# Self attention on all 128 rows: where in a step the copies of queries and keys, and the single results, are placed

**Trace summary.** How to read it: one execution, slowest core, us unless ns; L and a number is a source line. 1 busy time by engine, 2 the same in 40 slices (tenths; PEclk the granted TensorE clock), 3 DMA queues, 4 the chain that set the end, 5 groups by cost and what they waited for, 6 DMA issues and landing times.

```text
span 1305.2 us, 14347 instructions
## 1 busy us (share of the span) xinstructions
PE 990.8 (76%) x5226; PEld 555.1 (43%) x5226; DVE 605.6 (46%) x1598; ACT 460.1 (35%) x783; POOL 203.9 (16%) x200
## 2 busy tenths in 40 slices
PE   5787859977767739579888876786787788788892
PEld 2343436643333427447533333333443443435662
DVE  4345745464544423463343346455555455453531
ACT  2333324423222201123142334455545455553331
POOL 1000234233211110341110011001001001100222
PEclk7889879997767659877897898898978889898986
DMA  9300012313600011200100000000000000000112
GB/s 299 118 1 1 11 55 72 85 45 115 191 18 5 4 37 43 54 16 1 38 2 1 1 1 0 1 1 1 1 1 1 1 1 7 11 18 15 56 55 63
DMA packets 46285, 47.09 MB, mean 36 GB/s; under 512 B 5542, under 2 KB 36286, under 8 KB 45833
## 3 DMA queue, kind: packets, MB, share of 16 engines
q1 hardware_dynamic: 42120, 38.20, 9.4%
q0 software_dynamic: 4096, 7.99, 2.0%
HBM read 28.59 MB, written 17.83 MB: 36 GB/s over the span
## 4 chain that ended last, share of the span: by engine, by line
PE 57%; DVE 19%; ACT 8%; issue 7%; POOL 4%; DMA 3%; SPq 1%; POOLq 0%; DVEq 0%; ACTq 0%
PE PS L179 50%; DVE KB L1635 3%; DVE SR L2034 3%; ACT KB L1420 3%; PE PS L638 3%; DVE st L1526 1%; POOL RB L2327 1%; POOL OT L2243 1%; DVE Ht L1539 1%; PE PS L1109 1%; ACT PT L1441 1%; DVE OT L1678 1%; SPq L2369 1%; DMA QB<-SR 1%; POOL d L2317 1%
## 5 line engine op out<-in xcount | busy, mean ns | idle before, releaser
L2034 DVE TENSOR_REDUCE SR<-PS 128x2 fp32r<-128x1024 f32 x128 | 154.5, 1221 | 126.4 <-PE PS L179 125.4
L1277 ACT ACTIVATE PT<-PS 77x512 f32<-77x512 f32 x192 | 98.0, 590 | 178.3 <-PE PS L179 178.3
L179 PE MATMUL PS<-CX 32*77 32x512 f32 (+2 forms) x896 | 129.6, 595 | 18.8 <-DVE OT L1678 7.5
L1441 ACT ACTIVATE PT<-PS 128x1024 f32<-128x1024 f32 x103 | 104.9, 1028 | 98.6 <-PE PS L179 98.6
L2226 POOL TENSOR_TENSOR ve<-ve,nh 128x4 f32<-128x4 f32 x40 | 41.6, 1039 | 545.6 <-DVE ve L1534 545.5
L179 PE MATMUL PS<-QB,KB 128*128 128x512 f32 x256 | 96.3, 463 | 18.2 <-DVE SR L2034 10.0
L179 PE MATMUL PS<-KB,QB 128*128 128x512 f32 x256 | 101.0, 483 | 6.4 <-ACT KB L1420 3.4
L1635 DVE TENSOR_REDUCE KB<-PS 128x16 fp32r<-128x1232 f32 x48 | 69.1, 1439 | 69.1 <-PE PS L179 69.1
L179 PE MATMUL PS<-PT,RB 128*32 128x512 f32 x412 | 79.3, 699 | 23.4 <-ACT PT L1441 14.6
L179 PE MATMUL PS<-RA,RB 128*128 x152 | 85.4, 646 | 10.1 <-issue 3.8
L179 PEld LDWEIGHTS PS<-CX 32*128 32x128 f32 (+1 forms) x896 | 47.7, 194 | 66.2 <-issue 21.7
(11 more groups left out here) (281 smaller groups left out, 1549.0 us busy)
## 6 DMA issues: line engine op xcount, KB each, us to landing
RB<-d SPq DMA_DIRECT2D x16, 256.0 KB, 2.9
o<-CX SPq DMA_DIRECT2D x10, 256.0 KB, 2.4
RA<-in_l_w SPq DMA_DIRECT2D x1, 2304.0 KB, 11.2
d<-OT SPq DMA_DIRECT2D x2, 1024.0 KB, 6.5
RB<-in_l_w SPq DMA_DIRECT2D x1, 2048.0 KB, 8.7
RA<-in_l_w SPq DMA_DIRECT2D x1, 2048.0 KB, 15.5
d<-OT SPq DMA_DIRECT2D x2, 960.0 KB, 10.6
o<-PT SPq DMA_DIRECT2D x6, 256.0 KB, 2.3
```

Source lines behind the costliest of these rows:

```text
L179: return e.matmul(o, l, r, start=first, stop=last, skip_group_check=True)
L1277: e.activation(slot[s][0:NK, :], PS[0:NK, 4 + j, :], ACT.Exp, bias=0.0, scale=a.scale).then_inc(*expd(i, r, j))
L1441: e.activation(exps[p].rearrange("p (a n) -> p a n", a=2), PS[:, k:k + 2, :], ACT.Exp, bias=0.0, scale=a4.scale).then_inc(*expd("s", s, c, ...
L2034: e.tensor_reduce(o, PS[:, k:k + 2, :], AX, ALU.max).then_inc(*rmax("s", s, t, p2))
```

**Old kernel.**

- time, median of 3: 1294.96 us
- profiled execution: its own time / its span: 1306.95 us / 1305.2 us
- PE busy in the span: 990.8 us (76%)
- DVE, ACT busy: 605.6 us (46%), 460.1 us (35%)
- 784 to 1170 us (self attention): PE, DVE, ACT busy: 298.44, 202.39, 196.04 of 386 us
- 784 to 1170 us: granted clock of TensorE: 0.87
- chain that ended last, whole span: PE, DVE, ACT: 57%, 19%, 8%

**Computes.**

```python
hn = _layernorm(x, ln1_g, ln1_b)
q = (hn @ wq + bq).reshape(b, s, NH, D).transpose(0, 2, 1, 3)      # NH = 16, D = 8
k = (hn @ wk + bk).reshape(b, s, NH, D).transpose(0, 2, 1, 3)
v = (hn @ wv + bv).reshape(b, s, NH, D).transpose(0, 2, 1, 3)
scores = jnp.einsum('bhqd,bhkd->bhqk', q, k) / jnp.sqrt(jnp.float32(D))
attn = jax.nn.softmax(scores, axis=-1)
o = jnp.einsum('bhqk,bhkd->bhqd', attn, v)
o = o.transpose(0, 2, 1, 3).reshape(b, s, h)
x = x + (o @ wo + bo)
hn2 = _layernorm(x, ln2_g, ln2_b).reshape(-1, h)
logits = hn2 @ gate_w + gate_b                                     # gate of the experts behind it
```

**Modification.** The queries' and the keys' matmuls stay two parts of `first`, but the queries' copy on ScalarE becomes a part behind the queries' matmul, and the four copies of the keys, which were one part with one signal at their end, become four parts with a signal each. `first` has seven places (0.4 to 0.73) where it had two (0.45, 0.5). The places of `tail4` (normalising and projecting the outputs of a batch), `self_norms` (norm and projections of the next batch) and `route3` are moved, so that their single results fall before 0.52 or behind 0.76; the end of `self_norms` (the keys' split) passes into the next step. No instruction's shape or number changes.

```diff
--- before.py
+++ after.py
@@ -960,7 +960,7 @@
                     w.wait_ge(*qsplit.at("n", b, n))
                     mm(e, PS[:, k, :], SELm[:, 2 * n, g, :], N[0], True, False)
                     mm(e, PS[:, k, :], SELm[:, 2 * n + 1, g, :], N[1], False, True).then_inc(*(kproj if n else projected)("s", s))
-                    yield
+                    yield from idle(5 if n else 2)
 
             def second(s):
                 Q, K = QS[s % 3], KS[s % 3]
@@ -1410,17 +1410,17 @@
                     yield
 
             def first(s):
+                yield
                 w.wait_ge(*projected.at("s", s))
                 w.wait_ge(*qs_free(s))
                 e.activation(QS[s % 3], PS[:, banks.of(qact, "s", s), :], ACT.Copy).then_inc(*qact("s", s))
-                yield
+                yield from idle(2)
                 w.wait_ge(*kproj.at("s", s))
                 w.wait_ge(*ks_free(s))
                 for n in range(4):
-                    m = e.activation(KS[s % 3][n], PS[:, banks.of(kact, "s", s), :], ACT.Identity, bias=msk[:, 46 + n:47 + n],
-                                     scale=msk[:, 42 + n:43 + n])
-                m.then_inc(*kact("s", s))
-                yield
+                    e.activation(KS[s % 3][n], PS[:, banks.of(kact, "s", s), :], ACT.Identity, bias=msk[:, 46 + n:47 + n],
+                                 scale=msk[:, 42 + n:43 + n]).then_inc(*kact("s", s))
+                    yield
 
             def second(s):
                 yield from idle(8)
@@ -2006,7 +2006,7 @@
                 w.wait_ge(*pe2.at(15, "o"))
                 yield from layernorm(Xb[b], Yb[b], par, ("y", b), resid.at(20 + b), (None, 0))
                 yield from layernorm(Yb[b], Hv[par], par, ("s", b), normed.at("y", b), turned.at("s", b - 2) if b >= 2 else turned.at(22 + b))
-                yield from idle(3)
+                yield from idle(2)
                 vv = V4[par].rearrange("p (c h k) -> p c h k", c=4, h=16)
                 bv = bias[:, 896:1024].rearrange("p (h c) -> p h c", c=8)
                 w.wait_ge(*vproj.at("s", b))
@@ -2022,7 +2023,7 @@
                     yield
 
             def first(s):
-                yield from idle(2)
+                yield from idle(7)
 
             def second(s):
                 w.wait_ge(*(mxT.at("s", s - 2) if s >= 2 else scored.at(23, 3, 3)))
@@ -2662,7 +2663,7 @@
                 b, g = i // 4, i % 4
                 streams = []
                 if i < 16:
-                    streams.append((first(i), [0.45, 0.5]))
+                    streams.append((first(i), [0.4, 0.45, 0.5, 0.55, 0.61, 0.67, 0.73]))
                 if 1 <= i <= 16:
                     streams.append((second(i - 1), [0.01 + 0.122 * n for n in range(8)]))
                 if 2 <= i <= 17:
@@ -2676,12 +2677,15 @@
                 if i == 0:
                     streams.append((tail(23), 36))
                 if i >= 7 and g == 3:
-                    streams.append((tail4((i - 7) // 4), [0.1, 0.16, 0.22, 0.28, 0.43, 0.57, 0.7]))
+                    streams.append((tail4((i - 7) // 4), [0.16, 0.21, 0.26, 0.31, 0.36, 0.78, 0.84]))
                 if g == 2 and b < 3:
-                    streams.append((self_norms(b + 1), [0.02, 0.1, 0.12, 0.2, 0.22, 0.3, 0.32, 0.4, 0.55, 0.56, 0.67, 0.75, 0.83]))
+                    norms = self_norms(b + 1)
+                    streams.append((islice(norms, 12), [0.02, 0.1, 0.12, 0.2, 0.22, 0.3, 0.32, 0.4, 0.76, 0.8, 0.84, 0.9]))
+                if g == 3 and b < 3:
+                    streams.append((norms, [0.01, 0.1, 0.15, 0.2]))
                 if i in (8, 12, 16):
-                    streams.append((route3((i - 8) // 4), [0.02, 0.1, 0.12, 0.2, 0.32, 0.33, 0.45, 0.46, 0.49, 0.51, 0.53, 0.56, 0.59,
-                                                           0.62, 0.78, 0.79, 0.8, 0.92, 0.95]))
+                    streams.append((route3((i - 8) // 4), [0.0, 0.03, 0.06, 0.1, 0.14, 0.15, 0.28, 0.29, 0.32, 0.36, 0.4, 0.44, 0.48,
+                                                           0.52, 0.78, 0.79, 0.8, 0.92, 0.95]))
                 if i == 14:
                     streams.append((place3(0), 20))
                 weave(*streams)
```

**Outcome.** Faster: a run takes 3.1% less time than it did.

After the change the kernel takes 1254.08 us (median of 10 runs, 1248.42 to 1257.8), beside 1294.05 us for the kernel before in the same rounds (1288.51 to 1305.76). The ratio is 0.9693, with a 95% interval of 0.9663 to 0.9723: 40 us, or 3.1%, faster. The profiled execution took 1257.46 us (span 1255.7 us); that of the kernel before is from the slow end of its runs, 13 us over the median, so the two traces differ by more than the medians do.

The account below looks back on a forecast made before the run. The prediction took TensorE, with about 88 us of idle time, to bound the stage. Its terms, 20 + 9 + 5 - 9 = 25 us of gain, put the likeliest time at 1270 us, between 1248 and 1296 us.

Parts of the forecast that it names:

- What bounds the stage: TensorE, by its idle time: From 784 to 1170 us TensorE is busy 298.44 of 386 us; its about 88 us of idle time can be won.
- Split into single copies, the block no longer starves TensorE: Four key copies, 2.79 us as one block on ScalarE's chain, split to about 0.7 us each between exponentials, stop starving TensorE.
- 1.5 us net in each of 13 steps, 20 us: About 13 of 16 key-copy blocks lie in the chain, each losing 1.5 us net of waits passed to VectorE: 20 us.
- 9 us from the norms, their parts spread and moved: Serial norms passage of ScalarE and VectorE, 912.10 to 918.35 us, three times; spreading its parts gives 3 us each, 9 us.
- 5 us back from the clock, 9 us off for denser work: Less time at lower clock adds 5 us; longer-held bank, exponentials up to 0.7 us later and denser work take 9 us.
- The other side: 1310 us, if single results wait for the bank that the projected keys hold longer: Bank of projected keys read over a quarter step; single results there make TensorE wait 3 us in 16 steps: 1310 us.

**Why the prediction was right in direction and too small.**

The measured time, 1254.08 us, lies in the range of 1248 to 1296 us. The likeliest value, 1270 us, was 16 us too high: the forecast was a gain of 25 us and the measured one is 40 us. The main reason given for the gain, that the copies are split, was wrong. That the time came out in the range owes something to luck: the prediction saw that exponentials stand behind the copies, but looked for the gain in the copies' length. The places chosen for the four copies all lie behind the one exponential that matters, and that is what worked.

Some words for what follows. The stage runs in steps; a plain step has only the four parts of attention, the others also hold norms (the next batch's norm and projections), tails (a finished batch's outputs) or routing. A stand is a time in which TensorE waits. The single bank is the one PSUM bank that all single results share: projected queries and keys, norms, tails, routing.

**Main cause.** ScalarE takes its instructions in the program's order, and before the change the four copies of the keys (2.79 us together) stood ahead of an exponential whose result TensorE needs for its next product. The chain of a plain step before shows it (start us, length us, what; KB the copies, OT a copy of the outputs, PT the exponential):

```profile
859.45 2.79 ACT KB L1420 x4
862.23 0.49 ACT OT L1450
862.72 0.92 ACT PT L1441
863.64 0.14 issue
863.78 3.10 PE PS L179 x10
```

TensorE stood for 3.0 us in a step and often worked at the lower clock behind it. The change puts that exponential ahead of the copies. With the copies moved behind it and the output copy, and TensorE's and VectorE's programs untouched, the kernel before went from 1295.64 to 1278.5 us (ratio 0.9864) and its plain steps from 20.1 to 17.2 us. With everything else of the change in place, the copies in one block and only this exponential put back behind them, it took 1280.86 us (0.9886), against 1243.71 us (0.9569) with it ahead of them. By its page "PSUM — Partial Sum Buffer", section "Engine vs sequencer instructions", the Trainium skill has the queues of ScalarE, VectorE and GpSimdE strictly first in, first out. The trace agrees: the copies, the output copy and the exponential ran one behind the other, in the program's order, while TensorE stood.

The later place of the copies alone gave 17 us. The rest of the 40 us goes with two more things. One is the moved single results of norms and tails: a later block gives the single bank back later, and with the old places TensorE waited 3.8 us for it in a tails or norms step, where it had waited 2.4 us. The other is the queries' earlier places, worth some 0.8 us of a plain step. How the rest divides between the two wasn't measured.

**What bounds the stage: TensorE, by its idle time.** Right. From the first to the last transpose of maxima its idle time fell from 77.5 to 53.3 us, with VectorE's and ScalarE's work the same within 4 us.

**"Split into single copies, the block no longer starves TensorE."** This step failed. The split isn't what helps: with the four copies in one block again, but behind the exponential, the kernel took 1243.71 us (ratio 0.9569 to before, 0.9511 to 0.9627), and as changed, with four parts, 1254.08 us (0.9693, 0.9663 to 0.9723). The intervals don't touch, so the split costs about 1.2%. In the traces more than half of it is in the norms steps (27.5 against 24.6 us): the last copy comes later and with it the single bank, for which TensorE waits 1.8 instead of 0.9 us, and 2.1 us more are busy time, at a granted clock of 0.88 instead of 1.00. What I read as the length of the block was its place. The trace had both: the exponential stands in the chain behind the block and the short output copy.

**1.5 us net in each of 13 steps, 20 us.** Mis-sized. A plain step lost 4.1 us: 2.9 us of idle time and 1.2 us of busy time. I took half of the stand to be passed on to VectorE's maxima; nearly none of it was. With the copies and places of queries and keys changed in four full plain steps and two half-filled ones alone, the kernel took 1273.42 us beside 1300.13 us (ratio 0.9826), so the change in those few steps alone gave more than the 20 us.

**9 us from the norms, their parts spread and moved.** Not as an item of its own. With norms, tails and routing moved and the copies as before the kernel took 1296.03 us beside 1300.13 us (ratio 0.999, 0.995 to 1.003), no difference. Their 14.5 us of waits for the single bank turned into waits for the exponential behind it. The move of the routing seems to be a loss in itself: TensorE now waits 3.2 us in each of three steps for VectorE's normalised rows, where it waited 0.5 us.

**5 us back from the clock, 9 us off for denser work.** The sign of the balance was wrong. The granted clock of the stretch rose from 0.87 to 0.94. With the stand filled with repeated matmuls, in the kernel before, the profiled plain steps ran at a clock of 1.00 and were 1.2 us shorter in spite of more work. (That kernel was 0.6% slower as a whole; the matmuls are added in steps without this stand too.) So in the plain steps denser work was not granted less clock, and the low clock's price was some 1.2 us.

**The other side: 1310 us, if single results wait for the bank that the projected keys hold longer.** This was a real danger, for the most part avoided by the moves. With the copies later and the single results at their old places it appeared as named, 3.8 us in a tails and in a norms step, and not in all 16 steps. (With 3 us in 16 steps against a gain of 25 us the forecast's own terms give 1318 us, not 1310.) That kernel took 1278.5 us, since plain steps gained at the same time. After the change 1.3 us of it are left in a tails step and 1.8 us in a norms step.

**What stays open.** Norms, tails and routing were moved together. The steps' lengths say that norms and tails gain by it and routing loses (20.9 us at its old place, 23.1 us moved, with the same block of copies), but a kernel with the routing alone put back wasn't run. The worth of the queries' earlier places was read from plain steps only (17.2 against 16.4 us with the same block). A split with one copy ahead of the exponential and three behind it wasn't tried either, so that the length of what stands ahead doesn't count at all is not shown.

**What to carry to other kernels.**

When one engine starves another, look at what stands behind the long piece of work in its queue before cutting it up: with the one needed instruction ahead of the copies, four copies in one piece were about 1% faster than the same four spread out. A shared buffer or bank that is held longer must be cleared of its other users in the same change, and a half measured alone can show nothing, as the moved single results did here (0.999). A wait that a change removes may be there again one instruction later, if both end behind the same work, so the sum over all the waits is what counts.

**What the runs showed of the hardware that was not expected.**

The same stand has two prices. In two plain steps of the same execution of the kernel before, TensorE stood for 3 us at the same place. In the first one the clock stayed up:

```profile
844.89 0.59 PE L179 MATMUL PS<-PT,RB 128*32 128x512 f32 x1 [2.99 <-ACT mkb L1441]
```

In the next one the eight matmuls behind the stand took 1.93 us together, where those of the step before were through after 1.07 us:

```profile
863.78 1.93 PE L179 MATMUL PS<-PT,RB 128*32 128x512 f32 x8 [3.00 <-ACT PT L1441]
```

The windows of the two steps show the mean granted clock, 1.00 and 0.92:

```profile
831.80:850.60 18.80, 14.29 (x70) 6.76 (x69) 9.43 (x9) 11.98 (x15) 0.00 (x0) 1.00 0.01 1
850.60:870.90 20.30, 15.96 (x71) 7.39 (x70) 9.59 (x9) 11.99 (x15) 0.00 (x0) 0.92 0.01 2
```

The page "TensorE: Matmul & The Clock Gate" of the Trainium skill, section "What's actually happening", has the clock at one of two levels, 1.2 or 2.4 GHz. The tiles are in line with that, slower by a factor of 1.7 (1.06 us in place of 0.62 us) behind a stand that cost the clock, so 0.92 would be a mean over stretches at either level. With the exponential put back behind the copies, a stand of 2.48 us cost the clock and one of 2.50 us, in a later plain step, did not. So between stands of these lengths, the length doesn't tell which costs the clock; what does stays open. That may be why executions of one kernel differ. Over ten runs the kernel before spreads by 17 us, and so does the one with only the single results moved, which has the same stands. The kernel with the stands filled and the kernel after spread by 9 us each.
